# Two shared chunks in front of the row loop instead of three, and the last result tile stored by itself

## The chip, the core and the metric

The kernel runs on one core of one Trainium2 chip. The metric is the device time of one execution in microseconds (us); the runs of the kernel before took 1206.5, 1206.9 and 1210.03 us, median 1206.9.

Engines are named as in the profile: PE is TensorE (PEld its weight loads), DVE is VectorE, ACT is ScalarE, POOL is GpSimd, SP is SyncE, whose queue issues plain DMAs (SPq). POOL issues the indirect DMAs.

## What is computed

Two transformer layers on x of shape (4, 1024, 128) in float32: layer 0 with linear attention and a mixture of 8 experts, layer 1 with latent attention and a mixture of 16 experts plus a shared expert. Every part has a layer norm, modulation, and a gated residual. The change touches the last part alone, the experts of layer 1:

```python
logits = hidden @ router_w.T
top_vals, top_idx = jax.lax.top_k(logits, 1)
scores = jax.nn.sigmoid(...)
gate, up = jnp.split(jnp.einsum('nth,nhf->ntf', routed_in, gate_up_proj), 2, axis=-1)
routed_out = jnp.einsum('ntf,nfh->nth', up * jax.nn.silu(gate), down_proj)
shared = jax.nn.silu(hidden @ shared_gate_w.T) * (hidden @ shared_up_w.T) @ shared_down_w.T
x = x + gb * (shared + routed_out.sum(axis=0))
```

Each of the 4096 rows goes to one expert; the shared expert takes all rows.

## The kernel before

The last phase is `phase_ffn1` with the class `Shared`. Its order on PE is written out by hand:

- the norm, the transposes and the router's logits; then DVE and PE work out each row's place: a count per expert, ranks (`disp.ranks`), and the inverse list (`disp.inverse`) from which POOL's gathers take their row numbers (`gidx`).
- **Shared products in front.** The shared expert is cut into 8 chunks of 512 rows. A chunk is four up pairs (`up`, lines 1837 and 1838: a gate and an up product, 128x512), their silu and product, and one `down` (line 1879, 16 products that add up in one PSUM bank) with a `finish` on DVE (lines 1890 and 1893: times the modulation, added to x). The first `EARLY` chunks stand in front of the row loop; in them ACT copies both halves out of PSUM (`silu`, lines 1846 and 1848) and DVE multiplies the copies (line 1861).
- **The row loop** runs over 48 tiles of 128 sorted rows (`NS`), in groups of four (`GT`). POOL gathers a tile with one indirect DMA (line 1984). Before the third group it waits until the first eight gathers have landed; from the fourth group on, a group waits until PE has transposed the group three earlier (`x_T`, `WINDOW`). PE transposes a group (line 2229), DVE copies it (line 2124), then per tile: up and gate product (line 2239), silu (ACT, line 2048), product (DVE, line 2130), transpose (line 2246), copy (ACT, line 2054), down product (line 2256), copy to y (DVE, line 2136). SP stores every four tiles of y to `result1` (line 1952).
- **Behind the loop** PE waits for the last copy to y (`y_ready`, line 2260) and does the remaining chunks: the ups of a chunk, then the down of the chunk before it. POOL waits for all stores of `result1` (line 1988) and gathers the rows back in their old order, 32 indirect DMAs (line 1994) in batches of eight, with a wait for the landing of a batch before the next. DVE multiplies four tiles by the modulation (line 2144) and adds them to x (line 2151): one such pair a late chunk, the rest after the last. Where both parts of a chunk are added, SP stores it to the output.

```python
for c in range(EARLY, NC):
    for f in range(FCS):
        shared.gate(dve, c * FCS + f)
    if c > EARLY:
        shared.finish(dve, c - 1)
    weigh_routed(c - EARLY)
    add_routed(c - EARLY)
```

Layer 0 has a row loop of the same kind, with gathers on line 973, PE's products on lines 1120 and 1129 and DVE's operations on lines 1056 and 1062.

Of the kernel before, what the change touches and what calls it, by code (L numbers as in the profile page):

```python
# [890 lines left out]
GT = 4  # L891
# [907 lines left out]


NORM_LATER = 2 * TB
EARLY = 3
KEPT = 8
DRAIN = 2
SPLIT = 5
# [2 lines left out]
class Shared:  # L1808
# [11 lines left out]
    def bank_g(self, k):  # L1820
        return self.banks[(3 if k < EARLY * FCS else 0) + k % 2]

    def bank_u(self, k):
        return self.banks[(5 if k < EARLY * FCS else 2) + k % 2]

    def bank_d(self, c):
        return self.banks[(7, 6, 7)[c] if c < EARLY else 6 + c % 2]

    def up(self, pe, k):

        M, c, f = self.M, k // FCS, k % FCS
        if 2 <= k < EARLY * FCS:
            pe.wait_ge(self.u_out, k - 1)
        elif k >= EARLY * FCS + 2:
            pe.wait_ge(self.m_ready, k - 1)
# [31 lines left out]
    def down(self, pe, c):  # L1867

        if c == 1:
            pe.wait_ge(self.u_out, EARLY * FCS)  # L1870
        elif c == 2:
            pe.wait_ge(self.scaled, 1)
        elif c >= EARLY + 2:
            pe.wait_ge(self.scaled, c - 1)
        for t in range(4):
            for f in range(FCS):
                if t == 0:
                    pe.wait_ge(self.m_ready, c * FCS + f + 1)
                mm = pe.matmul(self.bank_d(c)[:, t * P:(t + 1) * P], self.m[c % 2][:, f, t * P:(t + 1) * P],  # L1879
                               self.M.wsd1[:, f, :], start=(f == 0), stop=(f == FCS - 1))  # L1880
        mm.then_inc(self.d_mm, 1)
# [14 lines left out]
def phase_ffn1(nc, D, M):  # L1896

    E, NS, NC = E1, NS1, 2 * B
    with Names(nc, "f1_") as n:
# [8 lines left out]
                                                       n.sem("e_silu_done"), n.sem("g_ready"))  # L1908
        g_T, gT_ready, mm2_done, y_ready = n.sem("g_T"), n.sem("gT_ready"), n.sem("mm2_done"), n.sem("y_ready")
        last_rows = n.sem("last_rows")  # L1910
        stored = [n.sem(f"stored{i}") for i in range(2)]
        gathered = [n.sem(f"gathered{i}") for i in range(WINDOW + 1)]
        weighed, x_steps, out_stored = n.sem("weighed"), n.sem("x_steps"), n.sem("out_stored")
# [10 lines left out]
        y = [room[:, NS - NT + (2 + i) * GT:NS - NT + (3 + i) * GT, :] for i in range(2)]  # L1924
# [10 lines left out]
        with nc.Block() as block:  # L1935
            @block.sync
            def _(sp):
                for dst, name in ((M.wsg1, "wsg1"), (M.wsd1, "wsd1")):
                    sp.dma_start(dst[:], D[name]).then_inc(ld_shared, 16)
                for dst, name in ((M.wgu1, "wgu1"), (M.wdn1, "wdn1")):  # L1940
                    sp.dma_start(dst[:], D[name]).then_inc(ld_experts, 16)
                for b in (B - 1, *range(B - 1)):
                    if b == B - 1:
                        sp.wait_ge(last_rows, 1)
                    else:
                        sp.wait_ge(rows_ready, b + 1)
                    sp.dma_start(hrows[b * L:(b + 1) * L, :].rearrange("(t p) e -> p t e", p=P),
                                 M.h[:, b * TB:(b + 1) * TB, :]).then_inc(h_stored, 16)
                rows_out = M.result1.rearrange("(s p) e -> p s e", p=P)
                for q in range(NS // GT):  # L1950
                    sp.wait_ge(y_ready, (q + 1) * GT)
                    sp.dma_start(rows_out[:, q * GT:(q + 1) * GT, :], y[q % 2]).then_inc(stored[q % 2], 16)
                for c in range(NC):
                    sp.wait_ge(x_steps, c + 1)
                    sp.wait_ge(shared.x_added, c + 1)
                    sp.dma_start(D["out"][c // 2].rearrange("(t p) e -> p t e", p=P)[:, 4 * (c % 2):4 * (c % 2) + 4, :],
                                 M.x[:, 4 * c:4 * c + 4, :]).then_inc(out_stored, 16)
                sp.wait_ge(out_stored, 16 * NC)

            @block.gpsimd  # L1960
            def _(pool):
# [15 lines left out]
                for k in range(NS):  # L1977
                    q = k // GT
                    if k == 2 * GT:
                        for done in range(2):  # L1980
                            pool.wait_ge(got[done], 16 * GT)
                    if k % GT == 0 and q >= WINDOW:
                        pool.wait_ge(x_T, q - WINDOW + 1)
                    pool.indirect_dma_start(  # L1984
                        out=row_tile(k), out_offset=None, in_=hrows[:, :],
                        in_offset=bass.IndirectOffsetOnAxis(ap=M.gidx[:, k:k + 1], axis=0)).then_inc(got[q % len(got)], 16)
                for s in stored:
                    pool.wait_ge(s, 16 * (NS // GT // 2))
                for i in range(NT):
                    c = i // 4  # L1990
# [177 lines left out]
            def _(pe):  # L2168
# [52 lines left out]
                for k in range(NS + LAG_Y + 1):  # L2221
                    q = k // GT
# [34 lines left out]
                                  start=True, stop=True).then_inc(mm2_done, 1)  # L2257

                pe.wait_ge(g_ready, NS)
                pe.wait_ge(y_ready, NS)  # L2260
                for c in range(EARLY, NC):
                    for f in range(FCS):
                        shared.up(pe, c * FCS + f)
                    if c > EARLY:
                        shared.down(pe, c - 1)
                shared.down(pe, NC - 1)
# [145 lines left out]
```

## Time and profile before

| | |
|---|---|
| median of three runs | 1206.9 us |
| the profiled execution | 1206.42 us, its span 1204.3 us |
| PE busy | 1046.1 us, 87% of the span |
| DVE busy | 944.2 us, 78% |
| ACT busy | 781.0 us, 65% |
| POOL busy | 331.2 us, 28% |

The profile is of one execution. Its span begins and ends a little inside the time measured (1206.42 - 1204.3 = 2.1 us lie around it). Times of rows are microseconds from the start of the span. PE's records say when its instructions went through the engine; the row of the engine that waits for one says when its result was seen. The last phase lies between about 1010 and 1204.3.

### The profile page before, as it was taken

What the parts mean: (1) busy time and instruction counts of PE and PEld (TensorE: products, weight loads), DVE (VectorE), ACT (ScalarE), POOL (GpSimd) and SP (SyncE); (2) the same over time, 40 slices, a digit from 0 to 9 for tenths busy, and PEclk for the clock granted to TensorE, in tenths of its full rate; (3) what the DMA queues carried; (4) which work ended last, traced back from release to release, by engine and by line L of the source; (5) the groups of instructions that cost most, each with busy time, mean ns of one, the idle gap of its engine ahead of it and who ended that gap; (6) DMA issues with size and microseconds to landing.
All of it is one profiled execution on the core that took longest, in us unless ns stands there. A gap on an engine that the chain in (4) does not pass through costs nothing. (4 is left out here: it accounts for less than half of the span.)

```text
span 1204.3 us, 23143 instructions
## 1 busy us (share of the span) xinstructions
PE 1046.1 (87%) x8725; PEld 487.7 (40%) x8726; DVE 944.2 (78%) x1442; ACT 781.0 (65%) x1559; POOL 331.2 (28%) x467
## 2 busy tenths in 40 slices
PE   6887579746778999999999999999999999787797
PEld 4675479723431222222222222222222259365555
DVE  7966434448789999999999999999999629944545
ACT  4543423224440899999999999999999966523321
POOL 4632456556730000000000000000000035166263
PEclk9987789969785999999999999999999999999999
DMA  7011346416993022202222111222020003213523
GB/s 232 1 36 36 95 150 184 135 36 142 169 213 103 2 35 34 34 6 31 34 34 34 22 15 33 35 34 34 3 34 3 3 2 132 71 44 86 82 60 81
DMA packets 93973, 76.71 MB, mean 64 GB/s; under 512 B 42884, under 2 KB 72836, under 8 KB 93352
## 3 DMA queue, kind: packets, MB, share of 16 engines
q1 hardware_dynamic: 89000, 65.27, 23.7%
q0 software_dynamic: 4864, 9.97, 4.5%
q8 instruction: 71, 1.16, 0.4%
q14 instruction: 38, 0.31, 0.1%
HBM read 47.74 MB, written 27.39 MB: 62 GB/s over the span
## 5 line engine op out<-in xcount | busy, mean ns | idle before, releaser
L1447 DVE TENSOR_REDUCE mx<-p_psA 128x1 f32<-128x1024 f32 x512 | 585.2, 1216 | 9.5 <-PE p_psA L1606 9.5
L1538 ACT ACTIVATE p_pt<-p_psS 128x512 f32<-128x512 f32 x1024 | 548.2, 596 | 37.9 <-PE p_psS L1628 18.2
L1641 PE MATMUL p_acc<-p_pt,V 128*32 128x256 f32 x4096 | 328.4, 392 | 15.4 <-ACT attn L1529 13.8
L1606 PE MATMUL p_psA<-K,Q 48*128 48x512 bf16 x1024 | 319.9, 395 | 9.4 <-DVE mx L1447 7.8
L1628 PE MATMUL p_psS<-Q,K 51*128 51x512 bf16 x1024 | 310.1, 384 | 0.0
L1641 PEld LDWEIGHTS p_acc<-p_pt,V 128*32 128x32 f32 x4096 | 81.9, 108 | 211.2 <-ACT p_pt L1538 110.5
L1364 POOL TENSOR_TENSOR mr<-zeros,mx 128x16 f32<-128x16 f32 x32 | 7.1, 221 | 547.1 <-DVE mx L1447 547.1
L1606 PEld LDWEIGHTS p_psA<-K,Q 48*128 48x128 bf16 x1024 | 57.0, 95 | 232.8 <-DVE mx L1447 197.8
L1628 PEld LDWEIGHTS p_psS<-Q,K 51*128 51x128 bf16 x1024 | 62.7, 93 | 18.1 <-ACT p_pt L1538 12.6
L1056 DVE TENSOR_TENSOR f_h<-f_bank,b 128x512 f32<-128x512 f32 x40 | 27.6, 690 | 40.8 <-PE f_bank L1120 31.2
L1016 ACT ACTIVATE f_h1T<-f_h 128x512 f32<-128x512 f32 x40 | 25.1, 629 | 46.7 <-DVE f_h L1056 40.1
L1129 PE MATMUL f_mod_ps<-w,f_h1T 128*128 x320 | 43.8, 281 | 7.3 <-issue 4.1
L2048 ACT ACTIVATE f_sg<-f_bank 128x128 f32<-128x128 f32 x48 | 13.3, 278 | 55.8 <-PE f_bank L2239 40.8
L1120 PE MATMUL f_bank<-f_xT,f_w 128*128 128x128 f32 x320 | 44.7, 285 | 1.6 <-DVE f_h L1056 0.8
L2239 PE MATMUL f_bank<-wgu,f_shared_kept 128*128 x96 | 31.7, 416 | 15.2 <-DVE f_shared_kept L2124 8.0
L1129 PEld LDWEIGHTS f_mod_ps<-w,f_h1T 128*128 128x128 f32 x320 | 39.8, 196 | 8.8 <-issue 8.8
L973 POOL DMA_INDIRECT h<-hrows,gidx x32 | 30.5, 952 | 42.9 <-DVE gidx L861 21.2
L1120 PEld LDWEIGHTS f_bank<-f_xT,f_w 128*128 128x128 f32 x320 | 40.9, 200 | 2.9 <-DVE f_h L1056 1.3
L1984 POOL DMA_INDIRECT h<-hrows,gidx x32 | 31.3, 978 | 34.9 <-DVE gidx L861 18.0
L1994 POOL DMA_INDIRECT h<-result,slot x32 | 31.0, 968 | 34.8 <-DMA result<-f_shared_kept 18.7
L1319 POOL DMA_INDIRECT h<-result,slot x32 | 33.1, 1034 | 23.8 <-DMA h<-hrows,gidx 10.7
L1837 PE MATMUL f_bank<-hT_l,wsg 128*128 128x512 f32 x64 | 34.5, 622 | 3.9 <-ACT f_shared_kept L1848 1.9
(330 smaller groups left out, 1404.2 us busy)
## 6 DMA issues: line engine op xcount, KB each, us to landing
f_w<-in_w SPq DMA_DIRECT2D x40, 256.0 KB
Q<-q_rows SPq DMA_DIRECT2D x32, 192.0 KB, 4.7
K<-k_rows SPq DMA_DIRECT2D x32, 192.0 KB, 5.2
hrows<-h SPq DMA_DIRECT2D x8, 512.0 KB, 3.2
result<-f_shared_kept SPq DMA_DIRECT2D x12, 256.0 KB
result<-f_y SPq DMA_DIRECT2D x10, 256.0 KB
V<-v_rows SPq DMA_DIRECT2D x16, 144.0 KB, 5.5
x<-in_x SPq DMA_DIRECT2D x4, 512.0 KB, 6.0
```

Of the source, the lines that this page charges most:

```text
L1120: mm = pe.matmul(ps1[j % 2][:, c * P:(c + 1) * P], w1[j % RING][:, c * P:(c + 1) * P], xT[j // GT % 2][:, j % GT, :], start=True, stop=True)
L1129: mm = pe.matmul(psY[j % 2][:, 0:P], h1T[j % RING][:, c, :], M.w20[:, bass.ds(expert[j], 1), c, :], start=(c == 0), stop=(c == FC0 - 1))
L1319: pool.indirect_dma_start(out=M.h[:, i, :], out_offset=None, in_=M.result0[:, :], in_offset=bass.IndirectOffsetOnAxis(ap=M.slot[:, i:i + 1 ...
L1447: dve.tensor_reduce(mx[v % 2][:, h, qt:qt + 1], psA[t][:], AX.X, ALU.max).then_inc(a_max, 1)
L1538: act.activation(pt[s % 2][:, head_at(s, j), :], psS[k % 3][:], ACT.Exp, scale=INV_SCALE).then_inc(s_out, 1)
L1606: mm = pe.matmul(psA[t][:, c * 512:(c + 1) * 512], Q[g % NBUF][rows, pair, q0:q0 + P], K[g % NBUF][rows, pair, c * 512:(c + 1) * 512], sta ...
L1628: pe.matmul(psS[k % 3][:], K[g % NBUF][rows, h // 2, kc * P:(kc + 1) * P], Q[g % NBUF][rows, h // 2, half * 512:(half + 1) * 512], start=T ...
L1641: mm = pe.matmul(acc[VW * h:VW * (h + 1), cols], V[g % NBUF][:, kc, h * (HD + 1):h * (HD + 1) + VW], pt[s % 2][:, h, cols], start=(kc == 0 ...
L1837: pe.matmul(self.bank_g(k)[:], M.wsg1[:, f * P:(f + 1) * P], tok, start=True, stop=True).then_inc(self.g_mm, 1)
L1984: pool.indirect_dma_start(out=row_tile(k), out_offset=None, in_=hrows[:, :], in_offset=bass.IndirectOffsetOnAxis(ap=M.gidx[:, k:k + 1], ax ...
L1994: pool.indirect_dma_start(out=M.h[:, i, :], out_offset=None, in_=M.result1[:, :], in_offset=bass.IndirectOffsetOnAxis(ap=M.slot[:, i:i + 1 ...
L2239: pe.matmul(ps1[j % 2][:, 0:2 * F1], xT[j // GT % 2][:, j % GT, :], M.wgu1[:, bass.ds(expert[j], 1), :], start=True, stop=True).then_inc(m ...
```

## The change

`EARLY` goes from 3 to 2, so that chunks 0 and 1 stand in front of the row loop and chunks 2 to 7 behind it. The bank of the early downs and one wait that belonged to the third of them are written for two. The last store of `result1` is split: three tiles when the 47th copy is done, the last tile alone when the 48th is. POOL waits for that store too. PE's wait for the last copy to y moves from ahead of the late chunks to ahead of the first late down.

```diff
-EARLY = 3
+EARLY = 2
...
     def bank_d(self, c):
-        return self.banks[(7, 6, 7)[c] if c < EARLY else 6 + c % 2]
+        return self.banks[7 - c if c < EARLY else 6 + c % 2]
...
         if c == 1:
             pe.wait_ge(self.u_out, EARLY * FCS)
-        elif c == 2:
-            pe.wait_ge(self.scaled, 1)
         elif c >= EARLY + 2:
...
-                for q in range(NS // GT):
+                for q in range(NS // GT - 1):
                     sp.wait_ge(y_ready, (q + 1) * GT)
                     sp.dma_start(rows_out[:, q * GT:(q + 1) * GT, :], y[q % 2]).then_inc(stored[q % 2], 16)
+                q = NS // GT - 1
+                sp.wait_ge(y_ready, NS - 1)
+                sp.dma_start(rows_out[:, q * GT:NS - 1, :], y[q % 2][:, 0:GT - 1, :]).then_inc(stored[q % 2], 16)
+                sp.wait_ge(y_ready, NS)
+                sp.dma_start(rows_out[:, NS - 1:NS, :], y[q % 2][:, GT - 1:GT, :]).then_inc(last_stored, 16)
...
+                pool.wait_ge(last_stored, 16)
                 for s in stored:
                     pool.wait_ge(s, 16 * (NS // GT // 2))
...
                 pe.wait_ge(g_ready, NS)
-                pe.wait_ge(y_ready, NS)
                 for c in range(EARLY, NC):
                     for f in range(FCS):
                         shared.up(pe, c * FCS + f)
+                    if c == EARLY + 1:
+                        pe.wait_ge(y_ready, NS)
                     if c > EARLY:
                         shared.down(pe, c - 1)
```

## Rows read from the trace of the kernel before

**Rows 1.** The chain of waits: start us, us, engine, output, line.

```profile
1060.05 4.68 PE f_bank L1879 x32
...
1200.16 0.69 DVE x L2151
```

**Rows 2.** Timeline of PE in front of the row loop: start us, us, operation.

```profile
1051.23 1.09 PE L1837 MATMUL f_bank<-hT_l,wsg 128*128 128x512 f32 x2
...
1071.67 0.60 PE L2229 MATMUL f_bank<-ident,h 128*128 128x128 f32 x4
```

**Rows 3.** Timeline of POOL: gathers 1, 8, 9, 17 and 21 of the row loop.

```profile
1052.88 1.39 POOL L1984 DMA_INDIRECT h<-hrows,gidx  x1 [17.95 <-DVE gidx L861]
...
1062.47 0.94 POOL L1984 DMA_INDIRECT h<-hrows,gidx  x1 [0.30 <-issue]
1065.79 1.19 POOL L1984 DMA_INDIRECT h<-hrows,gidx  x1 [2.38 <-DMA h<-hrows,gidx]
...
1077.83 0.94 POOL L1984 DMA_INDIRECT h<-hrows,gidx  x1 [0.60 <-issue]
...
1084.34 0.94 POOL L1984 DMA_INDIRECT h<-hrows,gidx  x1 [1.83 <-PE f_bank L2229]
```

**Rows 4.** Timeline of POOL: one group of gathers, the start and end of the last.

```profile
1114.61 0.95 POOL L1984 DMA_INDIRECT f_shared_kept<-hrows,gidx  x1 [1.40 <-remote]
...
1118.37 0.94 POOL L1984 DMA_INDIRECT f_shared_kept<-hrows,gidx  x1 [0.30 <-issue]
1120.63 0.94 POOL L1984 DMA_INDIRECT f_shared_kept<-hrows,gidx  x1 [1.32 <-remote]
...
1124.37 0.94 POOL L1984 DMA_INDIRECT f_shared_kept<-hrows,gidx  x1 [0.30 <-issue]
```

**Rows 5.** Timelines of PE and DVE: transposes of a group, copies of three groups.

```profile
1117.81 0.63 PE L2229 MATMUL f_bank<-ident,f_shared_kept 128*128 128x128 f32 x4
...
1120.39 0.69 DVE L2124 COPY f_shared_kept<-f_bank 128x512 f32<-128x512 f32 x1 [1.18 <-remote]
...
1130.58 0.69 DVE L2124 COPY f_shared_kept<-f_bank 128x512 f32<-128x512 f32 x1 [0.20 <-PE f_bank L2229]
...
1134.68 0.69 DVE L2124 COPY f_shared_kept<-f_bank 128x512 f32<-128x512 f32 x1 [0.20 <-PE f_bank L2229]
```

**Rows 6.** Timelines of POOL and DVE in layer 0's row loop.

```profile
145.05 0.94 POOL L973 DMA_INDIRECT h<-hrows,gidx  x1 [2.60 <-DMA h<-hrows,gidx]
...
153.78 0.94 POOL L973 DMA_INDIRECT h<-hrows,gidx  x1 [0.30 <-issue]
...
150.93 0.69 DVE L1056 TENSOR_TENSOR f_h<-f_bank,b 128x512 f32<-128x512 f32 x1 [3.21 <-PE f_bank L1120]
155.93 0.29 DVE L1062 TENSOR_TENSOR f_y<-f_mod_ps,b 128x128 f32<-128x128 f32 x1 [4.31 <-remote]
```

**Rows 7.** Timelines of PE and DVE behind the row loop.

```profile
1141.15 1.10 PE L1837 MATMUL f_bank<-hT_l,wsg 128*128 128x512 f32 x2 [0.47 <-DVE f_shared_kept L2136]
...
1152.93 1.13 PE L1837 MATMUL f_bank<-hT_l,wsg 128*128 128x512 f32 x2 [1.24 <-issue]
...
1178.25 3.73 PE L1879 MATMUL f_bank<-wsd,f_m 128*128 128x128 f32 x32
...
1188.96 7.31 PE L1879 MATMUL f_bank<-wsd,f_m 128*128 128x128 f32 x64
...
1150.85 0.69 DVE L2144 TENSOR_TENSOR f_shared_kept<-h,mod 128x512 f32<-128x512 f32 x1 [1.87 <-DMA h<-result,slot]
...
1196.72 0.69 DVE L2144 TENSOR_TENSOR f_shared_kept<-h,mod 128x512 f32<-128x512 f32 x1
...
1198.05 0.68 DVE L2144 TENSOR_TENSOR f_shared_kept<-h,mod 128x512 f32<-128x512 f32 x1
```

**Rows 8.** Timelines of DVE and POOL: the last copy to y, the first result gather.

```profile
1140.71 0.29 DVE L2136 COPY f_shared_kept<-f_bank 128x128 f32<-128x128 f32 x1 [0.31 <-PE f_bank L2256]
...
1144.05 0.95 POOL L1994 DMA_INDIRECT h<-result,slot  x1 [18.73 <-DMA result<-f_shared_kept]
```

**Rows 9.** Busy time by stretch; the last columns are PEclk, DMA share, GB/s.

```profile
1142.00:1143.00 1.00, 1.00 (x4) 0.43 (x3) 0.00 (x0) 0.60 (x1) 0.00 (x0) 1.00 0.81 250
```

More of the change, by code:

```diff
@@ L1910, in phase_ffn1 @@
         last_rows = n.sem("last_rows")
+        last_stored = n.sem("last_stored")
         stored = [n.sem(f"stored{i}") for i in range(2)]
```

## The prediction

> **What bounds it now.** I read the chain of waits first, then the timelines of TensorE (PE), GpSimd (POOL) and VectorE (DVE) over the last phase. In the chain the reader is to see that from the front products to the last add nothing outside this phase counts, and that PE carries the end: it closes with the DVE adds behind the last down product [rows 1]. PE's work is the same before and after; what the change can win or lose is idle time of PE and the short DVE tail behind it.
>
> PE's timeline shows that today PE comes late to the row loop. After the ranking's matmuls at 1051.2 it does five up pairs and three downs and makes the first transposes at 1071.67 [rows 2]. POOL began the gathers at 1052.88, had eight out by 1063.4, waited for their landing until 1065.79, and from its fourth group on (four gathers a group) waits for PE: a group may start only when the one three earlier is transposed. Its fifth and sixth group start at 1077.83 and 1084.34 [rows 3].
>
> From there the loop keeps time with POOL. A group of POOL starts, its fourth gather starts 3.74 us later, and the next group starts 2.26 us after that: 1114.61, 1118.37, 1120.63 [rows 4], a period of 6.02 us. PE does not need that long: the last two groups, when POOL has no gather left, come 4.10 us apart (1130.58 and 1134.68) [rows 5]. What lies between is odd. PE's transposes of one group stand in the records at 1117.81 to 1118.44, but DVE's copy of them, idle and waiting, starts at 1120.39 [rows 5], 2.02 us after the start of POOL's last gather [rows 4]. I read this as: while gathers are being issued back to back, what PE finishes is seen by the other engines only late, and all of it about 2 us after the last gather of the run has started.
>
> Two other places say the same. In layer 0's row loop POOL issues eight gathers in one run, 145.05 to 154.72; the DVE, which waits for PE, gets one product at 150.93 and the next at 155.93, after 4.31 us of idleness and 2.15 us after the eighth gather started [rows 6]. And the first down product in front of our loop took 4.68 us in the chain, to 1064.73 [rows 1], where a down needs 3.7 [rows 7]; it came free 2.26 us after the start of the eighth gather at 1062.47 [rows 3].
>
> **Part by part.** (a) One chunk leaves the front: four up pairs and one down on PE, eight ScalarE copies, four DVE products, and one finish of two DVE operations. PE is then ready for the loop at 1051.2 + 1.7 (one up pair) + 2 x 3.7 (two downs) = 1060.3 instead of 1071.67, 11.3 us earlier [rows 2, 7]. The cover that it loses is the chunk itself, which PE did while the gathers were issued; late next are the gathers. POOL's start hangs on the ranking and does not move; the third group still starts at 1065.79, as it waits for landings. The second down's result, like the first today, comes free at about 1064.7; the finish and the copy of the first transposes follow (1.4 + 0.7 us, DVE operations of 0.69 [rows 7]), so the loop's first matmul falls at about 1067 and the second group's transposes at about 1069 to 1070. By then POOL is in a run: groups three and four now follow each other without a pause, as the first transposes are long done, and its eighth gather starts at 1065.79 + 7 x 1.25 = 1074.5. With results released 2.2 us later, the second group's transposes are seen at 1076.7, and the fifth group of gathers starts there instead of at 1077.83. One more period of 6.0 puts the sixth at 1082.7 against 1084.34: **1.6 us earlier**, and from there the 6.02 us rhythm is the old one. Bounds: nothing at all, if the run leaves PE further behind; 3.3 if the second transposes slip out before the run holds them and POOL goes on for a third group in one run (twelfth gather at 1079.5, next group at 1081.7 instead of 1084.34, and 0.6 for the first period, which was 6.5).
>
> (b) The chunk comes back behind the loop. One chunk there costs PE 1188.96 - 1178.25 = 10.71 us [rows 7], all on the path, since PE sets the end. Its ScalarE part loses one operation a pair (the up product is read from PSUM). **+10.7**; a bound below has no row, as no chunk there is cheaper.
>
> (c) PE's wait for the last copy moves behind the first late chunk's ups and one more chunk's. It costs 0.47 us today [rows 7]. I count nothing: the DVE stops behind the first late chunk for the first routed rows (idle until 1150.85), and PE stalls for it until 1152.93 [rows 7]. An earlier start only makes that stall longer. Bounds 0 and -0.47. In front of the wait nothing is queued that it could delay.
>
> (d) The last result tile goes alone: thirteen result stores instead of twelve on SP, one more wait on SP and one at the head of POOL's queue, in front of the 32 result gathers, which waited for the same event already. Today the last copy ends at 1141.00 and POOL starts 3.05 us later [rows 8]. The data itself moved at 250 GB/s [rows 9]; three of four tiles, 0.197 MB, make 0.79 us and can now leave 0.6 us sooner. No row shows a 64 KB store to this tensor. Bounds: a loss of 0.4 (a second issue in SP's queue) and a gain of 0.79; I take **-0.5**, nearer to the row of the bytes. It counts, as the stall in (c) hangs on these gathers.
>
> (e) The tail: DVE adds one routed chunk per late chunk, so one pair of its operations less is left behind PE. Today the pairs run back to back, 1196.72 to 1198.05 = 1.33 us [rows 7], and DVE is still the later one at the end. **-1.3**; bounds 0 and -1.33.
>
> The two constants for banks and the wait dropped in the down of chunk 2 fall with that chunk: nothing.
>
> Sum against the profiled execution's 1206.42: +10.7 - 0.5 - 1.3 = 1215.3 with a loop that ends when it does today, and **1215.3 - 1.6 = 1213.7**. The median of the runs, 1206.9, lies 0.5 above that execution.
>
> **Rivals.** *Free loop.* The held results belong to a POOL that waits for PE, not to one that runs on; then the loop is bound by issue, 1.25 us a gather from 1065.79 without pause. The last gather starts at 1065.79 + 39 x 1.25 = 1114.5 instead of 1124.37, and all behind it comes 9.9 us earlier: 1215.3 - 9.9 = 1205.4, no slower than before. It decides where the loop gains over 8.9 us. For it speaks that PE needs only 4.1 us a group [rows 5]; against it the eight-gather run of layer 0 [rows 6]. The Trainium skill, "TensorE: Matmul & The Clock Gate", section on the per-tile semaphore tail, prices one increment by a matmul at 26.3 ns; by that no result would be held, and the time would be that of this rival. The trace here does not agree: 1.95 us lie between the last transpose's end and the copy that waits for it.
>
> *Half held.* Results pass now and then in a run, as the one at 150.93 [rows 6]; the loop gains 3.5 to 8 us: 1207.3 to 1211.8.
>
> *Worse.* The earlier loop meets the stores or the long run leaves PE a whole group behind: the loop ends later than today, above 1215.3.
>
> **Numbers.** A measurement of this kernel tells 0.3%, 3.6 us, from no change: slower means above 1210.5, faster below 1203.3. Held loop 0.62, all slower, its own range 1212.0 to 1215.7. Half held 0.14, of it 0.08 slower. Free loop 0.20, of it 0.05 faster and 0.15 the same. Worse 0.04. Together slower 0.74, same 0.21, faster 0.05. The range runs from 1204.5, which takes in most of the free loop, to 1215.8.
>
> **What would show it.** Right: first transposes near 1064 but POOL's fifth group near 1077, with one long run before it; groups 6 us apart; the last row copy near 1139.4; six late chunks of 10.7. Wrong: groups 5 us apart and a last copy near 1131 (free loop); a last down that no longer sets the end; PE not stalled for the first routed rows.

## The result, and the profile after

The change makes the kernel slower, by twice what was forecast. The runs of the changed kernel have a median of 1225.0 us against 1208.6 us for the kernel before beside it. The ratio is taken of the fast runs alone, without one slow run of 1235.65 us: 1.0121 with a 95% interval of 1.0096 to 1.0147, some 14.6 us. The forecast was 1213.7, a ratio of 1.006. The profiled execution took 1224.46 us (span 1222.4).

To see where it went, the last phase is cut at five places that both timelines show: the start of the first gather, the start of the last copy of a row result (DVE), the start of the first late down product (PE), the start of the last two downs, and the end of the span. The cuts are differences of row starts. Counting from the first gather leaves out the layers ahead of it, which move that gather between 1047.4 and 1057.6 us in the profiles of this study.

| us | before | after | difference | forecast |
|---|---|---|---|---|
| A: first gather to last copy (row loop) | 87.83 | 90.83 | +3.00 | -1.6 |
| B: last copy to first late down | 15.75 | 17.41 | +1.66 | -0.5 |
| C: first late down to the last two | 32.50 | 47.83 | +15.33 | +10.7 |
| D: last two downs to the end | 15.34 | 14.01 | -1.33 | -1.3 |
| sum | 151.42 | 170.08 | +18.66 | +7.3 |

**The row loop.** These are gathers of POOL after the change, by the timeline (start, duration, and in brackets the idle time before and what ended it); they answer to [rows 3, 4], with the result gathers of [rows 8] at the end.

```profile
1065.56 0.94 POOL L1988 DMA_INDIRECT h<-hrows,gidx  x1 [2.38 <-DMA h<-hrows,gidx]
...
1075.54 0.94 POOL L1988 DMA_INDIRECT h<-hrows,gidx  x1 [0.30 <-issue]
...
1079.28 0.94 POOL L1988 DMA_INDIRECT h<-hrows,gidx  x1 [0.30 <-issue]
...
1081.49 0.94 POOL L1988 DMA_INDIRECT h<-hrows,gidx  x1 [1.27 <-remote]
...
1092.35 0.94 POOL L1988 DMA_INDIRECT h<-hrows,gidx  x1 [6.17 <-PE f_bank L2234]
...
1098.34 0.94 POOL L1988 DMA_INDIRECT h<-hrows,gidx  x1 [1.31 <-PE f_bank L2234]
...
1146.94 0.94 POOL L1999 DMA_INDIRECT h<-result,slot  x1 [19.68 <-DMA result<-f_shared_kept]
...
1180.19 0.94 POOL L1999 DMA_INDIRECT h<-result,slot  x1 [0.30 <-issue]
```

The reader is to see twelve gathers in one run, from 1065.56 to 1079.28, then a group at 1081.49, the next one only 10.86 us later, and from there the 6 us rhythm. PE and DVE at the same time show why (PE answers to [rows 2, 5, 7]; L2234 are the transposes of a group, L1877 the down products, L1837 and L1838 the two halves of an up pair, L2244 the up and gate product of a tile):

```profile
1060.57 0.60 PE L2234 MATMUL f_bank<-ident,h 128*128 128x128 f32 x4
...
1069.21 0.60 PE L2244 MATMUL f_bank<-wgu,f_shared_kept 128*128 x2
...
1069.98 0.60 PE L2244 MATMUL f_bank<-wgu,f_shared_kept 128*128 x2
...
1071.76 0.66 PE L2234 MATMUL f_bank<-ident,h 128*128 128x128 f32 x4 [0.85 <-DMA h<-hrows,gidx]
1072.26 0.60 PE L2244 MATMUL f_bank<-wgu,f_shared_kept 128*128 x2
...
1082.09 1.22 PE L2244 MATMUL f_bank<-wgu,f_shared_kept 128*128 x2 [6.91 <-DVE f_shared_kept L2129]
...
1091.01 1.06 PE L2234 MATMUL f_bank<-ident,h 128*128 128x128 f32 x4
...
1155.33 1.87 PE L1837 MATMUL f_bank<-hT_l,wsg 128*128 128x512 f32 x2 [1.91 <-DVE f_m L1865]
...
1160.56 3.73 PE L1877 MATMUL f_bank<-wsd,f_m 128*128 128x128 f32 x32
1172.94 3.73 PE L1877 MATMUL f_bank<-wsd,f_m 128*128 128x128 f32 x32
...
1179.09 1.02 PE L1838 MATMUL f_bank<-hT_l,wsg 128*128 128x512 f32 x2
1180.72 1.13 PE L1837 MATMUL f_bank<-hT_l,wsg 128*128 128x512 f32 x2 [0.60 <-issue]
...
1183.53 1.12 PE L1837 MATMUL f_bank<-hT_l,wsg 128*128 128x512 f32 x2 [0.83 <-DVE f_m L1865]
...
1185.35 3.73 PE L1877 MATMUL f_bank<-wsd,f_m 128*128 128x128 f32 x32
1197.68 3.73 PE L1877 MATMUL f_bank<-wsd,f_m 128*128 128x128 f32 x32
1208.39 7.31 PE L1877 MATMUL f_bank<-wsd,f_m 128*128 128x128 f32 x64
```

DVE (L2129 copies a group's transposes, L2141 a row result, L2149 weighs routed rows, L1865 is the gate product of a late chunk, L1888 a finish):

```profile
1061.47 0.69 DVE L1888 TENSOR_TENSOR f_part<-f_bank,mod 128x512 f32<-128x512 f32 x1 [2.85 <-PE f_bank L1877]
...
1067.52 0.69 DVE L2129 COPY f_shared_kept<-f_bank 128x512 f32<-128x512 f32 x1
...
1081.26 0.69 DVE L2129 COPY f_shared_kept<-f_bank 128x512 f32<-128x512 f32 x1 [3.97 <-remote]
...
1092.11 0.69 DVE L2129 COPY f_shared_kept<-f_bank 128x512 f32<-128x512 f32 x1 [0.56 <-PE f_bank L2234]
...
1143.15 0.29 DVE L2141 COPY f_shared_kept<-f_bank 128x128 f32<-128x128 f32 x1 [0.31 <-PE f_bank L2261]
...
1153.25 0.69 DVE L2149 TENSOR_TENSOR f_shared_kept<-h,mod 128x512 f32<-128x512 f32 x1 [2.54 <-DMA h<-result,slot]
...
1182.78 1.43 DVE L1865 TENSOR_TENSOR f_m<-f_bank,f_shared_sg 128x512 f32<-128x512 f32 x2 [2.12 <-PE f_bank L1838]
```

And ACT (L2053 is the silu of a tile, which waits for that tile's L2244):

```profile
1069.84 0.28 ACT L2053 ACTIVATE f_sg<-f_bank 128x128 f32<-128x128 f32 x1 [0.32 <-PE f_bank L2244]
...
1074.11 0.28 ACT L2053 ACTIVATE f_sg<-f_bank 128x128 f32<-128x128 f32 x1 [3.82 <-PE f_bank L2244]
...
1083.38 0.28 ACT L2053 ACTIVATE f_sg<-f_bank 128x128 f32<-128x128 f32 x1 [8.83 <-PE f_bank L2244]
```

PE makes its first transposes at 1060.57 instead of 1071.67 [rows 2]; it was reckoned ready at 1060.3. The second down's result reaches DVE at 1061.47, where the prediction had 1064.7. The third group's transposes are done at 1072.42, but DVE, whose operations ahead of them wait for late results too and which stands idle for the last 3.97 us, copies them at 1081.26: 8.8 us late, and 1.98 us after the start of the run's last gather. Meanwhile POOL has issued all it may, and PE stands 6.91 us for want of that copy.

ACT shows that the results come through one by one, and not all behind the run's last gather. The sixth, seventh and eighth product of L2244 end at 1069.81, 1070.58 and 1072.86; the silu of the sixth starts 0.03 us later, that of the seventh 3.5 us and that of the eighth 10.5 us later, when the next group of gathers is already being issued. So PE's next four tiles are slow as well, the fourth group is transposed only at 1091.01, and POOL waits for that.

**The stretch behind the loop.** The transfers between 1143 and 1147 us, by the DMA view, hold three lines of interest (the first has 40 slices of 0.1 us), and the windows behind show PE's granted clock (the column of 1.00 ahead of the DMA share):

```profile
GB/s 0 0 0 0 0 0 164 61 251 292 276 271 282 266 267 261 200 31 10 10 10 5 10 10 20 20 26 21 20 0 0 0 0 0 0 0 0 0 0 0
...
q8 instruction: 1, 0.02, 1.9%
...
result<-f_shared_kept SPq DMA_DIRECT2D x1, 64.0 KB, 2.9
```

```profile
1152.00:1154.00 2.00, 1.42 (x4) 0.35 (x2) 0.71 (x2) 0.60 (x1) 1.70 (x2) 1.00 0.24 66
1154.00:1156.00 2.00, 0.67 (x1) 0.30 (x2) 1.87 (x3) 0.00 (x0) 1.39 (x3) 0.89 0.30 87
1156.00:1158.00 2.00, 2.00 (x4) 0.83 (x3) 0.00 (x0) 0.60 (x1) 0.73 (x1) 0.50 0.54 143
```

The 64 KB store of the last tile takes 2.9 us from issue to landing, beside one instruction transfer of 16 KB (a block of engine instructions, one packet); most of the bytes have passed by 1144.7 us, and a trickle goes on until 1145.9. POOL starts 3.79 us behind the last copy (3.34 before, [rows 8]), DVE gets the first routed rows at 1153.25, and PE stands 1.91 us instead of 1.24 [rows 7]. Behind that the granted clock is 0.50, the lower level of 1.2 GHz, and two up halves take 1.87 and 1.91 us instead of 1.02.

**The late chunks.** The downs of the first three pitches lie 12.38, 12.41 and 12.33 us apart, only the last 10.71. In the second of them PE ends an up product at 1180.11 (1179.09 + 1.02), but DVE's gate product, idle and waiting for it, starts at 1182.78, which is 2.59 us after the last of eight gathers, at 1180.19. PE stands 0.60 and 0.83 us in that chunk. It looks like the loop's picture over again, in the result gathers.

**The tail** is what was forecast: D is 1.33 us shorter.

### The profile page after: what moved, and what is told of

It is laid out like the page before. It is cut to its first block and busy times, and to the rows that moved or that the text cites. A ratio compares the mean times of both kernels' runs of the same rounds, so it can differ in the third digit from the quotient of the medians.

```text
span 1222.4 us, 23143 instructions
## 1 busy us (share of the span) xinstructions
PE 1048.6 (86%) x8725; PEld 488.0 (40%) x8726; DVE 945.4 (77%) x1442; ACT 778.4 (64%) x1555; POOL 329.6 (27%) x467
## 5 line engine op out<-in xcount | busy, mean ns | idle before, releaser
L2053 ACT ACTIVATE f_sg<-f_bank 128x128 f32<-128x128 f32 x48 | 13.3, 278 | 65.8 <-PE f_bank L2244 53.8
L2244 PE MATMUL f_bank<-wgu,f_shared_kept 128*128 x96 | 34.5, 449 | 19.9 <-DVE f_shared_kept L2129 13.1
L1852 ACT ACTIVATE f_shared_sg<-f_bank 128x512 f32<-128x512 f32 x24 | 14.3, 597 | 51.5 <-PE f_bank L1837 43.4
L1837 PE MATMUL f_bank<-hT_l,wsg 128*128 128x512 f32 x64 | 34.8, 625 | 8.2 <-DVE f_m L1865 3.6
L1999 POOL DMA_INDIRECT h<-result,slot x32 | 30.8, 961 | 35.6 <-DMA result<-f_shared_kept 19.7
```

The lines of the kernel that those rows point to most:

```text
L1837: pe.matmul(self.bank_g(k)[:], M.wsg1[:, f * P:(f + 1) * P], tok, start=True, stop=True).then_inc(self.g_mm, 1)
L1999: pool.indirect_dma_start(out=M.h[:, i, :], out_offset=None, in_=M.result1[:, :], in_offset=bass.IndirectOffsetOnAxis(ap=M.slot[:, i:i + 1 ...
L2244: pe.matmul(ps1[j % 2][:, 0:2 * F1], xT[j // GT % 2][:, j % GT, :], M.wgu1[:, bass.ds(expert[j], 1), :], start=True, stop=True).then_inc(m ...
```

## The experiments

Each line of this table is one profile, cut as above, with the time from the last copy to POOL's first result gather as "store", and the ratio of the timed runs to the kernel before. "two" and "three" are the chunks in front. e4, e15 and e17 leave gathers out and work on stale rows; they show causes and are no versions to use.

| run | front | A | store | B | C | D | sum | ratio (95%) |
|---|---|---|---|---|---|---|---|---|
| before | three | 87.83 | 3.34 | 15.75 | 32.50 | 15.34 | 151.42 | 1 |
| after | two | 90.83 | 3.79 | 17.41 | 47.83 | 14.01 | 170.08 | 1.0121 (1.0096-1.0147) |
| e1_move_alone | two | 86.77 | 4.71 | 18.33 | 42.90 | 14.04 | 162.04 | 1.0089 (1.0063-1.0115) |
| e2_rest_alone | three | 90.52 | 2.54 | 15.21 | 32.14 | 15.52 | 153.39 | 0.9987 (0.9967-1.0007) |
| e3_fours | two | 87.91 | 4.19 | 17.87 | 42.84 | 13.99 | 162.61 | 1.0046 (1.002-1.0072) |
| e4_no_gathers | two | 89.77 | 3.82 | 17.44 | 42.85 | 14.02 | 164.08 | 1.008 (1.0053-1.0107) |
| e5_pairs_early | three | 89.69 | 2.55 | 13.53 | 32.05 | 14.21 | 149.48 | 0.9982 (0.9959-1.0004) |
| e6_after_pairs | two | 90.63 | 4.13 | 13.53 | 47.32 | 12.99 | 164.47 | 1.0092 (1.0063-1.0121) |
| e7_short_runs | two | 85.45 | 3.99 | 15.93 | 43.30 | 13.98 | 158.66 | 1.0128 (1.0079-1.0176) |
| e8_after_again | two | 88.69 | 3.89 | 17.56 | 44.90 | 13.99 | 165.14 | 1.0114 (1.0074-1.0154) |
| e9_fetch_moved | two | 88.49 | 2.55 | 14.44 | 43.20 | 13.99 | 160.12 | 1.0055 (1.0032-1.0077) |
| e10_before_short | three | 91.27 | 3.32 | 15.62 | 32.16 | 15.61 | 154.66 | 1.0013 (0.9994-1.0032) |
| e11_best_three | three | 90.91 | 2.55 | 13.54 | 31.86 | 20.16 | 156.47 | 1.0026 (1.0003-1.0048) |
| e12_best_two | two | 88.27 | 2.54 | 13.53 | 43.26 | 13.01 | 158.07 | 1.0017 (0.9996-1.0039) |
| e14_wait_landed | two | 86.50 | 3.91 | 17.50 | 43.14 | 14.05 | 161.19 | 1.0082 (1.0062-1.0102) |
| e15_no_row_gathers | two | 64.31 | 4.21 | 17.80 | 47.34 | 14.02 | 143.47 | 0.988 (0.9861-0.9899) |
| e16_fetch_wait_fours | two | 86.49 | 2.55 | 14.39 | 42.85 | 13.99 | 157.72 | 1.004 (1.0025-1.0056) |
| e17_no_row_fours | two | 60.68 | 3.86 | 17.45 | 42.84 | 13.99 | 134.96 | 0.9823 (0.9793-0.9854) |

### Which part of the change carries it

**e1_move_alone**: the changed kernel with the store and the wait for the last copy as before.

```diff
-                for q in range(NS // GT - 1):
+                for q in range(NS // GT):
...
-                sp.dma_start(rows_out[:, NS - 1:NS, :], y[q % 2][:, GT - 1:GT, :]).then_inc(last_stored, 16)
...
-                pool.wait_ge(last_stored, 16)
...
+                pe.wait_ge(y_ready, NS)
                 for c in range(EARLY, NC):
...
-                    if c == EARLY + 1:
-                        pe.wait_ge(y_ready, NS)
```

> The chunk moved, but the store whole and the wait for the last copy in front of the late chunks as before. Theory (all of the loss comes with the moved chunk; the profile of the changed kernel puts it at +10.7 for the chunk, +2.4 for a later row loop, +4.6 for late chunks of 12.4 us instead of 10.7, +1.7 for a slow clock behind a stall, -1.3 at the tail): 1222 to 1225 us in the profiled execution, three late chunks at 12.4 us. Rival (the split store and the moved wait carry 2 us or more of it, the moved wait by making the stall before the first routed rows longer, so that the clock falls): 1220 to 1222.5, no slow up products behind the stall.

**e2_rest_alone**: the kernel before with just these lines the other way round, as the change has them.

> The kernel before with the split store and the moved wait, no chunk moved. Theory (these two are worth nothing that counts): within 1 us of the kernel before, ratio 0.999 to 1.001. Rival (the moved wait lengthens TensorE's stall before the first routed rows from 1.24 to about 1.7 us and the granted clock falls there to 0.5 for some 3 us): 1.5 to 2 us slower than before. The prediction's own term: 0.5 us faster.

The moved chunk carries most of the loss: 0.89% with it alone, nothing that counts without it. e1's profiled execution, 1221.16 us, lies in the rival's range, but not for the rival's reason: it is shorter because its late chunks stayed at 10.7, which the theory had at 12.4. Its clock fell all the same, behind a stall of 2.12 us with the wait in its old place, so the fall doesn't need the moved wait. The split store does what the prediction's upper bound said: POOL starts 2.54 us behind the last copy instead of 3.34 with three chunks (0.80 less; the bytes gave 0.79), and 3.79 instead of 4.71 with two. What is left to explain is why the same store, whole or split, takes 1.25 to 1.37 us longer with two chunks in front than with three.

### The store and the clock

In the profiles with the store at 3.79 us or more, an instruction transfer of 16 KB starts 0.5 to 1.5 us behind the last copy; with three chunks in front it starts 5.0 to 5.5 us ahead of it. TensorE passes the same instructions a chunk sooner or later, and the transfers should go with that; e9 tests it.

**e9_fetch_moved** shifts them by 32 small products more, in a stretch where PE waits anyway:

```diff
                 shared.up(pe, 1)
+                keep_clock(pe, M, banks[7], 32)
                 disp.ranks(pe)
```

> The changed kernel with 32 more small TensorE products into an unused bank in the ranking, where TensorE waits 4.5 us anyway, so that the 16 KB instruction transfer that runs beside the last result store (0.5 us behind the last copy in every profile with two chunks in front, 5 us ahead of it with three) falls some 5 us earlier. Theory (that transfer lets the last part of the store land 1.3 us later, this makes TensorE's stall before the first routed rows 1.9 us instead of 1.3, and the clock falls behind it): GpSimd's first result gather 2.5 us behind the last copy instead of 3.8, no product at the lower clock, from the last copy to the first late down 15 us instead of 17. Rival (the longer way is the chunk's own): 3.8 and 17 us as before.

The DMA view of e9, 1135 to 1138.7 us and then 1138.7 to 1142.7 (slices of 0.1 us), and PE's product behind the stall:

```profile
q8 instruction: 1, 0.02, 1.6%
...
GB/s 276 231 41 0 0 0 0 0 0 0 31 230 312 292 287 292 297 267 272 267 77 0 0 0 0 0 0 0 0 0 0 0 0 0 0 0 0 0 0 0
...
result<-f_shared_kept SPq DMA_DIRECT2D x1, 64.0 KB, 1.7
```

```profile
1150.08 1.13 PE L1837 MATMUL f_bank<-hT_l,wsg 128*128 128x512 f32 x2 [0.64 <-issue]
```

The transfer is now over before the store begins; the same 64 KB land in 1.7 us instead of 2.9, the stall is 0.64 us instead of 1.91, no product runs at the lower clock, and B is 14.44 instead of 17.41. The store has no trickle behind it. The same two cases stand in every profile with the split store: it lands in 2.9 to 3.3 us in the nine with the transfer beside it, and in 1.7 in the six without. The theory held, and the timed runs went from 1.0121 to 1.0055; of these 8 us B explains 3, and the rest stands in A and C, which are chance in part (below). The Trainium skill, "DMA: Bandwidth & Descriptors", section on why a DMA increments its semaphore by 16, says that a transfer counts as landed only when the last of the engines that carry it has reported. The traces agree: the trickle behind the rest is what POOL waits for, and it makes the whole store 1.2 us later. That it belongs to the one engine which carries the instruction packet (its transfers take 0.9 to 1.5 us) is inferred from these times.

What decides whether the clock falls isn't settled. It fell behind stalls of 1.91 to 2.36 us (after, e1, e3, e4, e8, e14, e15, e17), stayed at 1.00 behind 1.11 to 1.41 (before, e2, e10), but also behind the 2.13 us of e7.

### The late chunks

**e3_fours**: POOL waits for a landing after every four result gathers instead of eight.

```diff
-DRAIN = 2
+DRAIN = 1
```

> The changed kernel with its result gathers in batches of four, each waiting for the landing of the batch ahead of it, instead of batches of eight. Theory (late chunks take 12.4 us where TensorE's results are seen late, and that begins with the fifth gather of a run): all late chunks at 10.7, 5 us less than the changed kernel. Rival (the 12.4 us come from the order of VectorE's work against TensorE's, whatever GpSimd does): three chunks at 12.4 still, the same time.

**e4_no_gathers**: the result gathers of the first chunk alone.

```diff
-                for i in range(NT):
+                for i in range(4):
...
-                    dve.wait_ge(gathered[c % len(gathered)], 64 * (c // len(gathered) + 1))
+                    if c == 0:
+                        dve.wait_ge(gathered[0], 64)
```

> The changed kernel without 28 of its 32 result gathers (chunks 1 to 7 add stale rows instead of the routed results; VectorE's work stays as it is). Theory (the gathers are what stretches the late chunks): all late chunks behind the first routed rows at 10.7 us, some 5 us less than the changed kernel. Rival (VectorE's order): three chunks at 12.4, the same time.

**e6_after_pairs** changes VectorE's order in the changed kernel; e5 does the same with three chunks.

```diff
-                    if c > EARLY:
-                        shared.finish(dve, c - 1)
-                    weigh_routed(c - EARLY)
-                    add_routed(c - EARLY)
-                for c in range(NC - EARLY, NC - 1):
-                    weigh_routed(c)
-                    add_routed(c)
+                    if c > EARLY:
+                        pair(c - 2)
+                        shared.finish(dve, c - 1)
+                        if c >= 5:
+                            pair(c - 1)
                 weigh_routed(NC - 1)
```

(`pair(last)` weighs and adds the next chunk of routed rows if its number is not over `last`.)

> The changed kernel with that same order of VectorE's work. Theory (stall of 1.9 us, slow clock behind it 1.7 us, adds ahead of the last finish 1.0 us): 4.6 us less than the changed kernel. On the late chunks of 12.4 us: where they come from the gathers, chunks of 12 us and more can still stand in the trace; where from VectorE's order (finish and adds between two gate products), the chunks are at 10.7 and some 9 us are gained.

Without the later gathers, and with batches of four, all late chunks were at 10.7. With VectorE's order changed the stall went (B 13.53), but two chunks still took 14.1 and 12.3 us; so it isn't that order alone. But in e1 batches of eight did no harm either, so e3 alone proves little. The cleaner pair is e15 and e17, which differ in the batches alone; their row loop, without gathers, is told below.

**e17_no_row_fours** is e15 with the diff of e3.

> The kernel without the last 40 row gathers once more, its result gathers in batches of four. Theory (results are seen late from the fifth gather of a run on): all late chunks at 10.7 us instead of 12.2, some 4.5 us less than the same kernel with batches of eight (ratio 0.988), so about 0.984. Rival (the stretch has another cause, the batches have nothing to do with it): chunks of 12.2 us again, ratio 0.988.

The downs by PE's timeline, first e15 with batches of eight, then e17 with four:

```profile
1134.74 3.73 PE L1877 MATMUL f_bank<-wsd,f_m 128*128 128x128 f32 x32
1147.02 3.73 PE L1877 MATMUL f_bank<-wsd,f_m 128*128 128x128 f32 x32
1159.21 3.73 PE L1877 MATMUL f_bank<-wsd,f_m 128*128 128x128 f32 x32
```

```profile
1133.17 3.73 PE L1877 MATMUL f_bank<-wsd,f_m 128*128 128x128 f32 x32
1143.88 3.73 PE L1877 MATMUL f_bank<-wsd,f_m 128*128 128x128 f32 x32
1154.59 3.73 PE L1877 MATMUL f_bank<-wsd,f_m 128*128 128x128 f32 x32
```

12.28 and 12.19 us become 10.71. The timed runs gain another 0.6%, some 7 us, but not by the chunks alone: C is 4.5 us shorter in the profile, and A 3.6. Over all profiles with two chunks, batches of eight stretched C by 2 to 5 us in four of eight (42.84 is four chunks of 10.71), batches of four in none of four. That speaks for the batches, though half of the profiles with eight are clean too, so one pair can't prove it. Long runs of gathers can stretch the chunks, but don't always; what starts it in one profile and not in another stays open.

### The row loop

**e8_after_again**: the changed kernel, no diff.

> The changed kernel once more, unaltered, for a second profile of it. Theory (its front lets the second down product out before the first long run holds results, and so makes the run longer): again a run of twelve gathers or more in one, then a gap of some 10 us before a group, and the last copy 90 us or more after the first gather. Rival (the first profile was chance): groups 6 to 7 us apart from the start, last copy at 87. Late chunks of 12.4 us are expected again if batches of eight gathers hold results as a rule, and chunks of 10.7 if they do so only at times.

This time 16 gathers without a pause, and 10.3 us from the last group of them to the next, though A came out at 88.69. Two chunks stretched, to 11.9 and 11.6 us.

**e14_wait_landed** delays TensorE on purpose:

```diff
                         pe.wait_ge(got[q % len(got)], 16 * GT * (q // len(got) + 1))
+                        if q == 0:
+                            pe.wait_ge(got[1], 16 * GT)
```

> The changed kernel, in which TensorE's first transposes wait until the second group of gathers has landed too (13 us behind the first gather instead of 8 to 9), so that TensorE starts the loop 3 us later. Theory (results are held while GpSimd issues; an early start lets GpSimd run twelve gathers or more in one go and puts TensorE a group behind): no gap of 10 us between groups, last copy 86.5 to 88.5 us after the first gather instead of 88.7 to 90.8, so a later start and an earlier end. Rival (the loop only follows its start): last copy 91 to 93.

POOL's gathers of e14, and PE's first transposes, by the timeline:

```profile
1072.60 0.94 POOL L1988 DMA_INDIRECT h<-hrows,gidx  x1 [0.30 <-issue]
1076.36 0.95 POOL L1988 DMA_INDIRECT h<-hrows,gidx  x1 [0.30 <-issue]
1079.85 0.94 POOL L1988 DMA_INDIRECT h<-hrows,gidx  x1 [2.55 <-remote]
1085.85 0.94 POOL L1988 DMA_INDIRECT h<-hrows,gidx  x1 [1.30 <-PE f_bank L2236]
```

```profile
1061.99 1.09 PE L2236 MATMUL f_bank<-ident,h 128*128 128x128 f32 x4 [4.26 <-DMA h<-hrows,gidx]
```

PE starts 12.7 us behind the first gather instead of 8.3, and the loop ends earlier: 86.50 us after the first gather, ratio 1.0082 instead of 1.0121. The run still has twelve gathers, but the groups behind it come 6.0 us apart at once; no gap of 10 us. The other builds with two chunks and POOL's old lead sort themselves in the same way. Where DVE copies the first transposes 9.8 to 10.6 us behind the first gather (after, e4, e6, e8), A is 88.69 to 90.83; where it copies them at 13 us or later (e1, e3, e9, e14, e16), 86.49 to 88.49. The earlier start ends later.

Where no wait is added, what decides between the two, as far as the profiles show, is the clock ahead of the loop. These are rows of e1, the last up half in front and the finish of the second down:

```profile
1056.85 1.91 PE L1838 MATMUL f_bank<-hT_l,wsg 128*128 128x512 f32 x2
...
1068.94 0.69 DVE L1888 TENSOR_TENSOR f_part<-f_bank,mod 128x512 f32<-128x512 f32 x1 [4.86 <-remote]
```

The granted clock is 0.50 there (the lower level, 1.2 GHz), and the same half takes 1.02 us in the profile after, at 1.00. PE ends its second down 0.7 us later, and the run of eight gathers holds the result until 11.9 us behind the first gather, as the prediction had it; in the profile after it slips out at 9.2. So it is in all with two chunks: e1, e3, e7, e9, e15 and e16 have the slow half and the held result (11.8 to 11.9), the seven others have neither (8.4 to 9.2). e3 and e4 stand on different sides with the same program up to there, so nothing that was changed decides it.

**e15_no_row_gathers**:

```diff
-                for k in range(NS):
+                for k in range(2 * GT):
...
-                        pe.wait_ge(got[q % len(got)], 16 * GT * (q // len(got) + 1))
+                        if q < 2:
+                            pe.wait_ge(got[q], 16 * GT)
```

> The changed kernel without the last 40 of its 48 row gathers (groups three to twelve work on stale rows). Theory (nothing but the gathers holds TensorE's results and sets the 6 us rhythm): groups 4.1 us apart from the start, no result seen late, last copy some 58 to 62 us after the first gather instead of 90.8, the time some 28 us less. Rival (TensorE, ScalarE and VectorE need the 6 us themselves, or the instruction transfers do): groups of 6 us still, last copy at 80 or later.

DVE's copies and PE's transposes in the middle of e15's loop:

```profile
1078.98 0.69 DVE L2129 COPY f_shared_kept<-f_bank 128x512 f32<-128x512 f32 x1
1082.98 0.69 DVE L2129 COPY f_shared_kept<-f_bank 128x512 f32<-128x512 f32 x1
```

```profile
1082.32 0.63 PE L2235 MATMUL f_bank<-ident,h 128*128 128x128 f32 x4
```

Groups are 4.0 us apart, and the copy starts 0.03 us after the transposes end (1082.32 + 0.63), where the loop with gathers takes 2 us for that step. A is 64.31 us. So the 6 us and the late results are the gathers' doing. The Trainium skill's price of 26.3 ns for one increment ("TensorE: Matmul & The Clock Gate", the per-tile semaphore tail), which the prediction set beside its free loop, agrees with this step where POOL issues nothing. It doesn't where results are held: there they come 2 to 10.5 us late.

**e7_short_runs** holds POOL one group less ahead; **e10_before_short** does the same to the kernel before.

```diff
-                        pool.wait_ge(x_T, q - WINDOW + 1)
+                        pool.wait_ge(x_T, q - WINDOW + 2)
```

> The changed kernel with GpSimd one group of gathers less ahead of TensorE: a group starts when the one two earlier is transposed, instead of three. Theory (the long run of twelve gathers or more at the head of the loop is what puts TensorE behind by a group; it appears where TensorE is early): no run over eight gathers, no gap of 10 us between groups, the last copy of the loop 87 us after the first gather (changed kernel 90.8, before 87.8), 3 us less in all. Rival (being less far ahead costs a wait in each group): groups 7 us apart or more, the loop 8 us longer or more.

> The kernel before (three chunks in front) with GpSimd one group of gathers less ahead, as in the run with short runs. Theory (the loop's length is set by the gathers and by the long run, not by when TensorE comes to it): last copy 85 to 86 us after the first gather, as with two chunks in front (85.5), so 2 to 4 us less than the kernel before, which took 87.8. Rival (the 11 us that the front saves do count once the long run is gone): some 3 us or more later than with two chunks in front, 88 us and more.

e7's profile is the best of its kind (85.45, groups 6 us apart from the start), but its four timed runs, 1216.9 to 1229.9 us, don't bear it out, and e12 with the same wait shows twelve gathers in one run and a long gap again (the clock in front had not fallen there, as it had in e7). That it helps isn't shown. In e10 the expectation failed: A is 91.27. POOL, tied closer to TensorE, now waits for the third chunk too, so there an earlier TensorE is worth something (e10 and e11 91.27 and 90.91, e7 and e12 85.45 and 88.27).

### What is left, and the gains put together

**e16_fetch_wait_fours** puts the 32 products of e9, the wait of e14 and the fours of e3 into the changed kernel.

> The changed kernel with the 32 products that move the instruction transfer, the wait for the second group at the loop's start, and result gathers in batches of four. Theory (what stays is the chunk's 10.7, less 1.3 at the tail): 87.5 to the last copy, 14 to 15 to the first late down, 42.9 for the late chunks, 14.4 behind, 159 to 160 in all from the first gather, 8 us more than the kernel before (151.4), ratio 1.005 to 1.007. Rival (late chunks stretch for another reason than the batches): chunks of 11.5 us and more again, ratio over 1.009.

Every expected cut was met or beaten; the sum is 157.72, 6.3 more than before, and the timed ratio 1.0040, 4.8 us. That is what stays of the loss when the transfer, the early start and the batches of eight are taken away.

**e5_pairs_early**, **e11_best_three** and **e12_best_two** gather what looked like gains: e5 is e2 with the diff of e6, e11 is e5 with those of e3 and e7, e12 is the changed kernel with those of e3, e6, e7 and e9.

> The kernel before (three chunks in front) with the split store and the moved wait, and another order of VectorE's work behind the loop: the first pair of adds of routed rows comes a chunk later, where TensorE is busy with a down product, and from chunk 5 on there are two pairs a chunk, so that one pair is left at the tail. Theory (TensorE's stall before the first routed rows, 1.2 to 1.4 us, and the adds that hold back the last finish, 2.35 us, are VectorE's order alone): no stall, no lowered clock, the last finish within 0.1 us of the last down's end, in all 3.5 us less than the same kernel without it, ratio about 0.996 to before. Rival (the second pair of a chunk makes TensorE's third up product wait): chunks of 12 us, no gain.

> Three chunks in front, with everything that the runs so far show as a gain: split store, moved wait, VectorE's pairs early, GpSimd one group less ahead, result gathers in batches of four. Theory: from the first gather to the end 85.5 for the loop, 13.1 to the first late down, 32.1 for the late chunks, 14.6 behind, 145.5 in all against 151.4 for the kernel before; ratio 0.995 to 0.997. Rival (being less far ahead costs the loop what the long run cost): 149.5 as with the pairs alone, ratio 0.998.

> The changed kernel (two chunks in front) with the same set and the 32 products that move the instruction transfer. Theory (what is left of the loss is the chunk itself, as the loop gains nothing from an earlier TensorE): 85.5 + 13.1 + 42.8 + 13.5 = 155 us from the first gather to the end, 9.4 more than the same set with three chunks in front, and some 10 us less than the changed kernel. Rival (the front's 11 us come through once the held results are fewer): within 4 us of the same set with three chunks.

e5 is the best: PE has no stall before the first routed rows (B 13.53) and the whole phase takes 149.48 us; the timed ratio, 0.9982, can't be told from 1. Its tail gained 1.3 us against e2, not 2.35, since one pair still runs ahead of the last finish. e11 shows the price of fours: with three chunks the late part is short, the last result gathers come too late, and DVE waits 4.87 us for them (D 20.16). e12 against e11 went to the rival, 1.0017 and 1.0026; by the profiles e11 lost those 6 us in D.

## Why the prediction was wrong, by its own steps

- **What bounds the kernel: right.** PE carries the end, POOL's rhythm the loop, and results of PE are seen late while gathers are issued. e15 shows the last of these directly. PE's front came out as reckoned, 1060.57 (the list of signs had 1064).
- **(a), the loop 1.6 us earlier: the step that failed.** The prediction's upper bound described the start to 0.2 us: twelve gathers in one run, the last at 1079.28 (said: 1079.5), the next group at 1081.49 (said: 1081.7). What it missed is what follows. It took all held results to come free about 2 us after the run's last gather, and the 6 us rhythm to go on from there; but the results came one by one, one of them 10.5 us late, PE was a whole group behind, and the next group of gathers waited 10.86 us. That was its rival "worse", with a chance of 0.04. It was no rare case: e8, e4, e6 and e12 show it as well. Where the second down came free as late as the prediction said (e1, e3, e9), there was no such gap, but a run of twelve all the same, and A is 86.8 to 88.5. Over the builds without an added wait the loop gains nothing: 89.0 us on average with two chunks in front (after, e1, e3, e4, e6, e8, e9), 89.3 with three (before, e2, e5).
- **(b), +10.7 for the chunk: mis-sized.** C grew by 15.3 us. A chunk at rest costs 10.7 (e16), but three stood in the trace at 12.4, where DVE saw PE's results late behind a batch of eight. The prediction had found that effect in two loops and didn't look for it behind the loop, where the same kind of gathers runs; [rows 7] showed pitches from a stretch that happened to be free of it.
- **(c), the moved wait, 0: right** for the wait: from e1 to after, B gains 0.92 us, which is the store's 0.92. The stall that it named did grow, from 1.24 to 1.91 us, and the clock fell behind it; e9 cuts the stall to 0.64 and keeps the clock by moving the instruction transfer alone.
- **(d), -0.5 for the split store: right as far as it went** (0.80 in e2, where B is 0.54 shorter, 0.92 between e1 and after), but lost in the changed kernel to the transfer beside the store, which costs 1.24 us there and 1.7 more by the clock. No step of the prediction asked where instruction transfers fall.
- **(e), -1.3 at the tail: right**, 1.33.

Of the 11.4 us between the profile's +18.7 and the forecast's +7.3, (a) and (b) have 4.6 each, the stretch of (c) and (d) 2.2. So the mechanism of held results was right, and drawn too narrowly. With the early start, the batches of eight and the transfer taken away, e16 comes to +6.3 in the profile, near the +7.3 forecast, but partly by luck: its loop is shorter by an added wait for TensorE, not by an earlier start.

## What to carry to other kernels

Time freed ahead of a stage is worth nothing until the stage's own pacer moves, and an earlier start can even end later: look at what the partner engine does with it, and follow the first two or three periods, not one. Price moved work by rows from the place where it will run, with what runs beside it there. Moved instructions also move the instruction transfers; look for them beside each transfer that somebody waits for.

## What the runs showed of the hardware

- Results of PE reach VectorE 0.03 us after the end when POOL issues no gathers (e15). Early in a run of gathers they still pass (0.03 us to ScalarE, 1069.84 in the profile after); at the end of a run of four they are 2.0 us late, and in a run of twelve 8.8 us to VectorE and 10.5 us to ScalarE. A first release comes 2.0 to 2.6 us after the start of the run's last gather; what stands behind it can be held by the next run. Why isn't known.
- An instruction transfer of 16 KB beside a 64 KB store makes it land in 2.9 to 3.3 us instead of 1.7.
- The first gather, 70.4 us behind the last ScalarE row of attention in each profile, starts between 1047.4 and 1057.6 us: so most of the scatter of the timed runs seems to come from ahead of the phase that was changed. Cuts from a landmark inside the phase tell differences apart where single times don't: in the two profiles of the changed kernel (after, e8) B and D agree to 0.15 us, A and C to 2 or 3.
